# A windowed softmax whose subtraction and sum move into ScalarE's exponential, and combine gates read in place

**Trace summary.** How to read it: one execution, slowest core, us unless ns; L and a number is a source line. 1 busy time by engine, 2 the same in 40 slices (tenths; PEclk the granted TensorE clock), 3 DMA queues, 4 the chain that set the end, 5 groups by cost and what they waited for, 6 DMA issues and landing times.

```text
span 4269.5 us, 69598 instructions
## 1 busy us (share of the span) xinstructions
PE 3340.9 (78%) x21394; PEld 2548.5 (60%) x21394; DVE 2927.1 (69%) x7370; ACT 1742.0 (41%) x3521; POOL 2378.1 (56%) x1974
## 2 busy tenths in 40 slices
PE   5879877887779887877577769998988888886751
PEld 2655656566555666666355547776777666775540
DVE  3967878677876887887477777666777777752222
ACT  2544544444444554454223224444444444432320
POOL 2776778777886787876233343334344544433234
PEclk9999999999999999999787779999999999988985
DMA  6988998899889999897311124444555555456754
GB/s 234 355 321 317 371 360 320 313 354 379 334 295 338 357 355 348 345 357 299 101 50 50 50 78 139 141 140 135 162 164 162 172 167 169 149 179 203 213 175 141
DMA packets 454643, 991.94 MB, mean 232 GB/s; under 512 B 76340, under 2 KB 253940, under 8 KB 453128
## 3 DMA queue, kind: packets, MB, share of 16 engines
q0 software_dynamic: 192000, 675.39, 42.9%
q1 hardware_dynamic: 262280, 312.11, 23.1%
HBM read 825.79 MB, written 161.52 MB: 231 GB/s over the span
## 4 chain that ended last, share of the span: by engine, by line
PE 18%; DVE 12%; issue 8%; POOL 6%; ACT 3%; DMA 3%; SPq 2%; DVEq 0%; ACTq 0%; POOLq 0%
PE py L1680 4%; PE ph L1671 3%; DMA w<-in_w 2%; PE fa L1723 2%; POOL slots L1102 2%; PE ga L1827 2%; POOL got L1144 2%; DVE prob L1503 1%; PE ga L1814 1%; DVE ln_stats L1433 1%; PE fa L1705 1%; DVE top L1502 1%; DVE prob L1500 1%; PE pt L1654 1%; POOL ln_rs L1114 1%
## 5 line engine op out<-in xcount | busy, mean ns | idle before, releaser
L320 POOL DMA_INDIRECT rows<-table,idx_all x1152 | 1484.9, 1289 | 499.1 <-issue 271.8
L489 DVE SCALAR_TENSOR_TENSOR mixed_sb<-rows,wts_all,mixed_sb 128x256 f32<-128x256 f32 x3456 | 1405.2, 480 | 406.1 <-ACT mixed_sb L348 399.8
L651 PE MATMUL ps_conv<-sampled,weights 128*128 128x256 f32 x4608 | 1132.9, 390 | 1.9 <-ACT conv_sb L364 1.3
L651 PEld LDWEIGHTS ps_conv<-sampled,weights 128*128 128x128 f32 x4608 | 860.0, 197 | 105.1 <-issue 5.2
L348 ACT ACTIVATE mixed_sb<-rows,wts_all 128x256 f32<-128x256 f32 x1152 | 553.3, 504 | 528.7 <-DMA rows<-table,idx_all 518.8
L638 PE MATMUL ps_turn<-ident,mixed_sb 128*128 128x128 f32 x2304 | 388.8, 293 | 357.5 <-DVE mixed_sb L489 356.7
L638 PEld LDWEIGHTS ps_turn<-ident,mixed_sb 128*128 128x128 f32 x2304 | 259.2, 146 | 571.9 <-DVE mixed_sb L489 553.0
L1114 POOL TENSOR_TENSOR ln_rs<-ln_var,c_power 128x4 f32<-128x4 f32 x64 | 65.8, 1029 | 773.6 <-DVE ln_var L1439 773.1
L1144 POOL DMA_INDIRECT got<-results,cidx x256 | 254.1, 992 | 323.9 <-DVE cidx L1585 226.0
L1322 DVE TENSOR_TENSOR ys<-py,b 128x256 f32<-128x256 f32 x288 | 121.9, 423 | 434.8 <-PE py L1680 396.5
L1680 PE MATMUL py<-w,hid_t 128*128 x1152 | 318.8, 401 | 46.4 <-DVE ys L1322 38.8
(11 more groups left out here) (188 smaller groups left out, 4402.9 us busy)
## 6 DMA issues: line engine op xcount, KB each, us to landing
w<-in_w SPq DMA_DIRECT2D x288, 256.0 KB
xs<-slots SPq DMA_DIRECT2D x288, 128.0 KB
results<-ys SPq DMA_DIRECT2D x288, 128.0 KB, 3.0
table<-tok SPq DMA_DIRECT2D x68, 512.0 KB, 8.5
rows<-table,idx_all POOLq DMA_INDIRECT x1152, 6.7
raw<-in_x SPq DMA_DIRECT2D x8, 2048.0 KB, 15.4
conv_raw<-conv_sb SPq DMA_DIRECT2D x32, 512.0 KB, 7.6
firsts<-first SPq DMA_DIRECT2D x32, 512.0 KB, 2.7
```

Source lines behind the costliest of these rows:

```text
L320: pool.indirect_dma_start(rows[:, g % RING, :], None, tables[b], bass.IndirectOffsetOnAxis(idx_all[:, par, r, j, q, t:t + 1], 0))\
L489: ins = dve.scalar_tensor_tensor(mixed_sb[:, g % (2 * MIX), :], rows[:, g % RING, corner * C:(corner + 1) * C], wts_all[:, par, r, j, q, t ...
L651: last = pe.matmul(ps_conv[:, m, 0:STEP], weights[:, t, h, m * P:(m + 1) * P], sampled[:, pair % FILES, h, :], start=(t == 0 and h == 0), ...
```

**Old kernel.**

- time, median of 3 runs: 4255.32 us (4238.94 to 4256.56)
- profiled execution: time, span: 4271.39 us, 4269.5 us
- TensorE matmul (PE) busy: 3340.9 us, 78% of the span
- VectorE (DVE) busy: 2927.1 us, 69%
- GpSimd (POOL) busy: 2378.1 us, 56%
- ScalarE (ACT) busy: 1742.0 us, 41%
- mean granted clock of TensorE: 0.92 of full speed

**Computes.**

```python
x = x + conv(gn(x))
t = to_tokens(x)
# attention, in windows of p = 64 tokens
sim = einsum('bwphd,bwqhd->bhwpq', q, k) * scale
sim = sim + rel_pos[:, idx][None, :, None]
sim = where(mask[None, None], -inf, sim)
probs = softmax(sim, axis=-1)
att = einsum('bhwpq,bwqhd->bwphd', probs, v)
t = t + att @ w_out.T + b_out
# experts, the two best of 8 for each token, gates rw made to sum to 1
for e in range(E):
    h = gelu(tokens @ w1[e] + b1[e])
    out = out + combine[:, e:e + 1] * (h @ w2[e] + b2[e])
```

**Patch.** The maximum is now taken negated and goes as a bias into the exponential, so the subtraction falls away on VectorE. ScalarE runs one exponential per head and sub-tile, 16 to a half, each of 64 columns with its sum accumulated, so VectorE's sum falls away too. `shifted` is raised by the maximum. The copy of the gates into `cgate` falls away, and the combining reads `gate_hist` directly.

```diff
-        cgate = sb("cgate", [P, 2, TOP_K * SUBS])
...
-        FRONT_K, BACK_K, ROUTE_K, PLACE_K, TABLE_K = 2, 11, 13, 7, 15
+        FRONT_K, BACK_K, ROUTE_K, PLACE_K, TABLE_K = 2, 7, 13, 7, 15
...
             def exp_scores(i, v):
                 act.wait_ge(shifted, 2 * i + v + 1)
-                act.activation(prob[:, 2 * v:2 * v + 2, :], prob[:, 2 * v:2 * v + 2, :], ACT.Exp).then_inc(exped, 1)
+                for u in (2 * v, 2 * v + 1):
+                    for h in range(HEADS):
+                        k, cols = u * HEADS + h, slice(h * WIN, (h + 1) * WIN)
+                        last = act.activation(prob[:, u, cols], prob[:, u, cols], ACT.Exp, bias=top[:, k:k + 1],
+                                              accum_out=total[:, k:k + 1])
+                last.then_inc(exped, 1)
...
-                backed(i, dve.tensor_reduce(top[:, v * GROUP:(v + 1) * GROUP], grid(v), AX_X, ALU.max))
-                dve.tensor_tensor(grid(v), grid(v), wide(top, v), ALU.subtract).then_inc(shifted, 1)
+                dve.tensor_reduce(top[:, v * GROUP:(v + 1) * GROUP], grid(v), AX_X, ALU.max, negate=True)\
+                   .then_inc(shifted, 1)
...
                 dve.wait_ge(exped, 2 * i + v + 1)
-                backed(i, dve.tensor_reduce(total[:, half], grid(v), AX_X, ALU.add))
                 backed(i, dve.reciprocal(inverse[:, half], total[:, half]))
...
-                    dve.tensor_copy(cgate[:, par, :], gate_hist[:, which, :])
...
-                        dve.scalar_tensor_tensor(acc[:, u, :], got[:, 0, u, :], cgate[:, par, u:u + 1], acc[:, u, :],
+                        dve.scalar_tensor_tensor(acc[:, u, :], got[:, 0, u, :], gate_hist[:, c, u:u + 1], acc[:, u, :],
...
-                        dve.scalar_tensor_tensor(acc[:, u, :], got[:, 1, u, :], cgate[:, par, SUBS + u:SUBS + u + 1],
+                        dve.scalar_tensor_tensor(acc[:, u, :], got[:, 1, u, :], gate_hist[:, c, SUBS + u:SUBS + u + 1],
```

**Estimate beforehand.** The prediction took the serial softmax steps, with TensorE waiting for VectorE and ScalarE, as the bound. Its stage terms of +57, +46 and +40 us made +143 us, so 4395 us, 8 times in 10 between 4300 and 4490.

**Outcome.** Run time went up by 3.4%.

| | before | after |
|---|---|---|
| time, median | 4252.18 us (4238.94 to 4256.56, 4 runs) | 4394.27 us (4388.78 to 4405.34, 4 runs) |
| ratio to before, 95% interval | | 1.0343, 1.0311 to 1.0375 |
| ScalarE busy | 1742.0 us | 2018.5 us |
| VectorE busy | 2927.1 us | 2741.7 us |
| TensorE matmul busy | 3340.9 us | 3379.2 us |

The busy times and the clock are those of the profiled executions. VectorE lost 185 us of work and ScalarE gained 277 us.

A forecast was written before the change was run, and what follows sets the result against it.

The forecast's parts named there:

- serial chain: Token stage, loop of softmax steps: VectorE, ScalarE, VectorE run in turn, TensorE waits for both halves; 6.6 us a step removed.
- credit for the subtraction: VectorE, softmax halves: two subtractions a step, mean 1638 ns each, removed from the serial stretch, 3.28 us.
- credit for the gate copy: VectorE, 14 combining steps: the lost copy saves up to 3.00 us each, just ahead of a TensorE wait.
- attention alone, 9 steps: Steps without experts: 12.2 us added, 7.8 saved including both sums; +4.4 us each, +40 us.
- with experts, 9 steps: Steps with experts alone: 12.2 us added, 6.6 removed, 0.7 for the table load; +6.3 us each, +57 us.
- with combining: 14 steps that also combine: the experts' loss less the gate copy of up to 3.00 us; +3.3 each, +46 us.
- The price of a head: ScalarE, one 64-column exponential with its sum: between 0.2 and 0.43 us, likeliest 0.38; 32 a step, 12.2 us.
- the line through the two instructions without one: ScalarE exponentials before: 213 ns at 32 columns and 1057 at 1024, giving about 0.24 us for 64 columns alone.
- the table load: Steps with experts: the 1.28 us load ends some 0.7 us after the maximum, no longer hidden by the subtraction.
- The strongest way to the other side: ScalarE: small exponentials overlap, sum free, head 0.15 us, all lost VectorE work counts; near 4215 us; faster given 0.08.

**Why the prediction came out right, and which of its steps were off.**

**The main cause.** The loss is the number of instructions on ScalarE, which stand one after another in a stretch where VectorE and TensorE wait for them. Each step does its softmax in two halves. A half took 1.06 us on ScalarE in one instruction and takes 5.4 us in 32: 16 exponentials and 16 readouts of a sum. Three runs split the measured +3.4%. With the subtraction in the bias but only two exponentials a half the kernel took 4222.57 us against 4247.73 before, -0.6%. With sixteen exponentials and the sum on VectorE it took 4333.86 against 4245.90, +2.15%. With the accumulated sums it is the changed kernel, +3.4%. So dropping the subtraction is worth about -26 us, going from two instructions to sixteen costs about +118 us, and the accumulated sum in place of VectorE's costs another 54 us or so (differences of the ratios, times 4250 us; the intervals allow 8, 19 and 22 us either way).

**The forecast and its direction held.** It said that removing 6.6 us a step from a serial chain and adding 32 small exponentials to it makes the kernel slower, 4395 us; the time is 4394.27 us. That it fits so closely is partly chance, since several steps of the sum were off and cancelled: some 50 us too much for the small exponentials stood against too much credit for the subtraction, 42 us of credit for the gate copy that did not come, and 20 to 25 us of TensorE's clock that was left out. By stage (steps 0 to 8 do attention alone, 9 to 17 also experts, 18 to 31 also combine):

| | forecast | measured |
|---|---|---|
| one head on ScalarE | 0.38 us (0.2 to 0.43) | 0.33 us |
| attention alone, 9 steps | +40 us | +30.0 us |
| with experts, 9 steps | +57 us | +66.6 us |
| with combining | +46 us (14 steps) | +46.1 us (13 steps) |
| rest | 0 | +6.8 us |

**The price of a head was too high.** The prediction took 0.24 us for 64 columns and most of another fixed part of 0.19 us for the sum. The readout does take 187 ns, but it overlaps its neighbours, and the exponential is 333 ns and not 240; it is 333 ns without the sum too, and with a bias 512 columns take 714 ns where the line through the two instructions without one gives 621, so the difference comes with the bias. From head to head 0.33 us pass. Over 32 heads the error is 1.6 us a step, some 50 us of the sum. In the steps of attention alone the same sum with 0.33 us a head gives +2.8 us a step where +4.4 was forecast; +3.3 was measured.

**The subtraction was priced too high, and not all of it was on the path.** The prediction took 3.28 us a step for two subtractions, from a mean of 1638 ns. That mean mixes subtractions that ran free and ones that waited (least, median and greatest ns over all steps of the kernel before), for instance beside an addition of GpSimd that ended at 3153.25, 1.1 us ahead of the end of the subtraction:

```profile
L1503 DVE TENSOR_TENSOR prob<-prob,top x64: 1224/1226/3423, 2083.9 to 3779.5; 128x1024 f32<-128x1024 f32 x64
```

```profile
3150.99 3.36 DVE L1503 TENSOR_TENSOR prob<-prob,top 128x1024 f32<-128x1024 f32 x1
```

```profile
3150.92 2.33 POOL L1095 TENSOR_TENSOR xl<-xl,yl 128x1024 f32<-128x1024 f32 x1
```

Two free ones are 2.45 us. The kernel with one maximum for eight heads tests this term: counted as the prediction counted, with 3.28 us a step off, 0.55 on for ScalarE and 0.7 on for the table load in 23 steps, it should by estimate have gained some 72 us, and at the free price some 46; it gained 26. The added work did not reach the time in full either: sixteen exponentials a half instead of two are 3.92 us instead of 1.33, 166 us over the 64 halves, and cost 118. So that all of it lies in a serial stretch held only in part, on both sides of the sum; where the rest is hidden was not traced.

**TensorE's clock was left out.** In the steps with experts TensorE now stands still for up to 5 us behind the second half's exponentials. The next products then run at half the clock; here are two windows of the changed kernel, right after such a wait and 7 us later (length, busy us of the engines, PEclk):

```profile
2684.90:2688.30 3.40, 3.37 (x14) 3.12 (x15) 2.14 (x3) 3.31 (x7) 0.00 (x0) 0.58 0.02 6
2692.20:2694.00 1.80, 1.80 (x15) 1.42 (x15) 1.70 (x5) 1.38 (x5) 0.00 (x0) 1.00 0.72 213
```

The granted clock is 0.58 of full speed, mostly the lower level of 1.2 GHz, and then 1.00, the level of 2.4 GHz. With four extra products in that wait the granted clock of the stage with experts rose from 0.92 to 0.96, and the kernel took 4374.44 us, about 20 us less. The clock lies on the path there, and some 20 us of its cost came back; it still fell at other places of the step. With nine products, which outlasted the wait, nothing was gained: 4398.66 us.

**The table load is exposed about as forecast.** The prediction had 0.7 us between the end of the maximum and the end of the load. In the changed kernel the first exponential starts 0.73 to 0.75 us after the maximum in 15 of the 21 steps with this load, and 1.41 to 1.45 us after it in the other six, some 4 us more in all. In five steps of the kernel before, too, the load ended as late as 1.39 to 1.57 us after the maximum. So this does not explain why the steps with experts lost 7.4 us where 6.3 was forecast. The stage with experts became 11.6 us shorter with four extra products on TensorE; how the rest of its loss divides is open.

**The credit for the gate copy was wrong.** The prediction counted 3.00 us in each of the 14 combining steps as won with the copy, though the copy took that long in only eight of them. The kernel before without the copy took 4252.48 us, ratio 1.0001 (0.9980 to 1.0022): nothing. The 3 us were a wait for GpSimd's addition, and they moved to the next VectorE instruction, a 128x64 comparison that took 3.04 us in place of 0.21. With the copy kept and only the softmax changed the kernel took 4396.65 us, ratio 1.0344, the same as the whole change. Still the combining steps lost only 3.5 us where the steps with experts lost 7.4. The reading from the traces is that these steps already held VectorE up for GpSimd, and that this wait now lies inside the longer one for ScalarE: in a combining step of the changed kernel VectorE waits 1.74 us for ScalarE behind it. The size of the forecast for these steps was right for another reason than the one given.

**The strongest way to the other side did not occur.** It put the time near 4215 us if small exponentials took 0.15 us with a free sum. Without the sum they follow each other after 0.24 us, and with the sums made by VectorE the kernel stayed 2.15% slower than before; a sum that costs nothing was not seen, as the readout adds 0.09 us a head. By the prediction's own terms a head of 0.15 us, 4.8 us a step, would have given some 4160 us and not 4215.

**What to carry to other kernels.**

Folding a subtraction or a sum into ScalarE's activation is paid per instruction: a bias per head forces one instruction per head, here 0.24 us each and 0.33 us with an accumulated sum, against 1.06 us for all sixteen heads at once. Count instructions times their spacing before counting the passes saved on VectorE, and look for a coarser bias, as one maximum for eight heads was here, that keeps the instructions wide. Such a shared maximum is safe only where no head's own maximum lies so far below it that its exponentials vanish. Price an instruction by its free duration and not by a mean that holds waits. A tiny instruction with a long duration can be a wait: find what ends at the same moment, because taking the instruction away can leave the wait to its neighbour.

**What the runs showed of the hardware.**

- An exponential with an accumulated sum is two instructions on ScalarE: the ACTIVATE, 333 ns for 64 columns with a bias, and ACTIVATION_READ_ACCUMULATOR, 187 ns. The readout adds 0.09 us to the spacing of the heads, 0.33 against 0.24 us.
- A VectorE instruction can take fourteen times its time behind a GpSimd addition: 3.04 us instead of 0.21 for a 128x64 comparison of two SBUF inputs.
- TensorE ran its first products after a wait of some 4 us for ScalarE at a granted clock of 0.58, and four extra products in that wait made the kernel some 20 us faster.
